# Memory attention: the residual goes from VectorE to ScalarE and GpSimd, the output product in between the next turn's context transposes

## The chip, the core and the metric

The kernel runs on one NeuronCore of a Trainium2 chip. The core has five engines with a queue of instructions each: TensorE (PE; PEld is its loading of weights), VectorE (DVE), ScalarE (ACT), GpSimd (POOL) and SyncE (SP), which here only issues transfers. They meet through semaphores alone. The metric is the device time of one execution in microseconds (us), as the median of the runs shown.

## The reference

The kernel computes four layers over x of shape 32 x 100 x 256 (b, s, d). Only the first is touched: an attention over a memory, the context of 1444 rows a batch entry, that serves as keys and as values, and in which each query keeps its 54 highest scores.

```
qkv = x @ W_qkv.T ; Q = qkv[..., :D]          # x here is the normalized x
scores = coef * einsum('bsd,bnd->bsn', Q, ctx)
scores = scores - max(scores, axis=-1)
thr = top_k(scores, 54)[0][..., -1:]
scores = where(scores < thr, -inf, scores)
att = softmax(scores, axis=-1)
x = x + einsum('bsn,bnd->bsd', att, ctx) @ W_o.T
```

Behind it come a mixture of experts, an attention with 16 heads over the same context and a gated feed-forward layer; they stay as they are.

## The kernel before

memory_attention runs one turn for each of the 32 batch entries b, in a pipeline over the engines. All is f32. The names of the tiles are those of the rows: ctx (the context, four buffers), ctxT (the context turned, in SBUF), ctr (two PSUM buffers for turning it), scores_ps and scores (the scores in PSUM and, two buffers, in SBUF), candidates and top (the search for the 54 highest), att (the weights, not divided by their sum), attT (att turned), at (two PSUM buffers for that), ov (one PSUM bank: its first 256 columns hold the mix of context rows, its last 256 the output product y), oT (the mix in SBUF), X (the running x).

**TensorE** runs in a turn b, in this order: turn_context for b + 1 (L477: 24 transposes in six groups of four, each group waits until ScalarE has emptied its ctr buffer), turn_weights for b - 1 (L499: 12 transposes in three groups over two at buffers), scores for b + 1 (L488), mix for b - 1 (L510: 24 products of the turned weights and the context; then, when ScalarE has copied the mix to oT, L515: the output product y = oT by o0T), and short_rows for b (L467: one product that counts the rows for which the short search did not do). A count above zero makes VectorE search the whole scores, which takes some 24 us more; in the profiled execution that is one turn of the 32. In a trace each f32 product shows as two matmuls.

**VectorE** runs choose(b): 48 maxima over 30 columns each (L642), eighth (L646), seven rounds of maxima and replacements over the candidates (L623 to L630), short (L649, which TensorE's L467 waits for), then the residual of the entry before, residual(b - 1) (L670: X = y * rinv + X, straight out of PSUM, behind TensorE's L515), the copy of the count (L653, behind L467), reading the count into a register and a branch (L654 to L659), att with its row sum esum (L663, 100x1444) and rinv, the reciprocal of esum (L666), for whose end it waits before the next turn's maxima.

**ScalarE** runs in a turn: the six copies ctr to ctxT (L555), the four copies at to attT (L577, L579), exp into att (L570, behind VectorE's nmax), scores_ps to scores (L561), ov to oT (L584) and the look at the mask (L566: its absolute sum). **GpSimd** only copies the queries of an entry to qb (L453). SyncE loads context and mask and stores ctxT.

The order on each engine is the order in which the code is written. Loops: TensorE's goes over four turns, VectorE's and ScalarE's over two; the first and last turns are written out. stand_alone is one increment of a semaphore that nobody waits for; it keeps two waits apart.

## Time and profile before

| | us |
|---|---|
| median of 3 runs | 3365.07 |
| lowest, highest | 3362.05, 3366.08 |
| the profiled execution, its time | 3364.57 |
| its span in the trace | 3362.8 |

| engine | busy, us | share of the span |
|---|---|---|
| TensorE, matmul | 2946.6 | 88% |
| TensorE, weight load | 1970.2 | 59% |
| VectorE | 2004.2 | 60% |
| ScalarE | 1660.3 | 49% |
| GpSimd | 581.0 | 17% |

The shares are means over all four layers. The memory attention lies between 105.25 us (the first maximum) and 771.2 us (the end of the last residual) of the span, so what a change in it does is read there: in a turn every engine comes by once, and the question is which one the others wait for.

### The profile page before, as it was taken

The page shows a single profiled execution, that of the slowest core. Times are in us where ns is not written, and L with a number is a line of the kernel's source. Part 1 is how long each engine was busy: PE and PEld are TensorE (multiplying, and loading weights), DVE is VectorE, ACT ScalarE, POOL GpSimd, SP SyncE. Part 2 cuts the span into 40 slices and gives each one's busy share as a digit, 9 for nine tenths or more (in the row PEclk, how much of TensorE's full clock was granted, in tenths as well). Part 3 has the DMA queues.
Part 4 walks back from the last instruction along what each step waited for, and adds up shares of the span by engine and source line. Part 5 has one row for each costly group of instructions (what it writes and reads, how often), then busy time and mean ns, then how long its engine had stood idle before and what let it go on. Part 6 is the DMA issues. An engine that isn't in the chain of part 4 may idle for free. (4 is left out here: it accounts for less than half of the span.)

```text
span 3362.8 us, 79612 instructions
## 1 busy us (share of the span) xinstructions
PE 2946.6 (88%) x29357; PEld 1970.2 (59%) x29357; DVE 2004.2 (60%) x5803; ACT 1660.3 (49%) x2587; POOL 581.0 (17%) x650
## 2 busy tenths in 40 slices
PE   4789969884999996899999999999999999999537
PEld 3466646663666664466666666666666666666314
DVE  3577787773245355555656565656565656566376
ACT  2344434441334342355555555555555555555447
POOL 0000000000000001432323232323232323231000
PEclk7899989985999997999999999999999999999869
DMA  2554434421001002645453535353535353534201
GB/s 61 194 192 179 174 142 189 171 106 53 9 28 31 27 28 74 146 98 133 98 135 98 135 96 136 96 137 95 138 94 138 92 140 92 140 92 106 76 14 35
DMA packets 116608, 354.73 MB, mean 105 GB/s; under 512 B 11917, under 2 KB 43545, under 8 KB 108185
## 3 DMA queue, kind: packets, MB, share of 16 engines
q1 hardware_dynamic: 116376, 351.20, 37.2%
q8 instruction: 200, 3.28, 0.4%
q14 instruction: 32, 0.25, 0.0%
HBM read 142.22 MB, written 66.98 MB: 62 GB/s over the span
## 5 line engine op out<-in xcount | busy, mean ns | idle before, releaser
L1579 DVE TENSOR_REDUCE block_max<-front 100x1 f32<-100x512 f32 (+1 forms) x1536 | 958.4, 653 | 694.4 <-PE front L1349 690.4
L1507 ACT ACTIVATE probs<-hs 128x800 f32<-128x800 f32 (+1 forms) x768 | 619.9, 837 | 100.4 <-PE hs L1385 98.5
L1349 PE MATMUL front<-k_stack,hq_stack 96*100 96x512 bf16 (+1 forms) x1536 | 511.7, 377 | 19.7 <-DVE block_max L1579 13.5
L1385 PEld LDWEIGHTS hs<-hq_stack,k_stack 99*128 99x128 bf16 x6144 | 356.0, 98 | 104.7 <-ACT probs L1507 12.5
L1556 POOL TENSOR_TENSOR k_rest<-k_rest,k_parts 128x512 f32<-128x512 f32 (+1 forms) x192 | 211.5, 1101 | 1172.4 <-ACT k_parts L1488 1171.5
L1385 PE MATMUL hs<-hq_stack,k_stack 99*128 99x100 bf16 x6144 | 404.3, 207 | 3.3 <-ACT probs L1507 2.1
L1337 PE MATMUL front<-wvT,hctxT 128*128 128x256 f32 x1536 | 382.1, 392 | 5.1 <-ACT k_rest L1486 3.7
L1332 PE MATMUL front<-hctxT,wkT 128*128 128x512 f32 (+1 forms) x768 | 357.0, 589 | 20.3 <-DMA hctxT<-context_turned 16.2
L1401 PE MATMUL hacc<-probs,values 128*17 128x100 f32 x12288 | 345.9, 251 | 6.2 <-ACT probs L1507 5.6
L1401 PEld LDWEIGHTS hacc<-probs,values 128*17 128x17 f32 x12288 | 247.1, 97 | 164.7 <-issue 136.3
L1492 ACT ACTIVATE values<-front 128x512 f32<-128x512 f32 x192 | 114.5, 597 | 461.1 <-PE front L1337 461.1
L1337 PEld LDWEIGHTS front<-wvT,hctxT 128*128 128x128 f32 x1536 | 276.3, 189 | 67.9 <-issue 29.5
L1349 PEld LDWEIGHTS front<-k_stack,hq_stack 96*100 96x100 bf16 x1536 | 161.9, 124 | 147.6 <-issue 75.2
L1486 ACT ACTIVATE k_rest<-front,bk 128x512 f32<-128x512 f32 (+1 forms) x192 | 127.2, 662 | 219.1 <-PE front L1332 182.4
L871 PE MATMUL ey<-W,hT 128*100 128x256 f32 x1024 | 226.4, 380 | 0.0
L1561 POOL TENSOR_TENSOR k_parts<-k_rest,k_parts 128x512 bf16<-128x512 f32 (+1 forms) x192 | 211.0, 1099 | 15.4
L510 PEld LDWEIGHTS ov<-attT,ctx 128*128 128x128 f32 (+1 forms) x1536 | 193.1, 200 | 22.3 <-issue 11.5
L510 PE MATMUL ov<-attT,ctx 128*128 128x100 f32 (+1 forms) x1536 | 202.8, 289 | 1.3 <-ACT attT L579 1.3
L861 PE MATMUL up<-XNT,W 128*128 (+1 forms) x512 | 186.0, 510 | 17.2 <-ACT hT L933 10.6
L871 PEld LDWEIGHTS ey<-W,hT 128*100 128x100 f32 x1024 | 169.5, 167 | 49.7 <-issue 1.4
L1332 PEld LDWEIGHTS front<-hctxT,wkT 128*128 128x128 f32 x768 | 131.9, 191 | 112.2 <-issue 101.3
L642 DVE MAX8 candidates<-scores 100x8 f32<-100x30 f32 (+1 forms) x1536 | 143.1, 174 | 63.3 <-ACT scores L561 47.5
(267 smaller groups left out, 3245.4 us busy)
## 6 DMA issues: line engine op xcount, KB each, us to landing
k_stack<-k_parts SPq DMA_DIRECT2D x384, 361.0 KB, 7.0
context_turned<-ctxT SPq DMA_DIRECT2D x32, 1444.0 KB, 5.5
hctxT<-context_turned SPq DMA_DIRECT2D x32, 1444.0 KB, 11.2
ctx<-in_ctx_dram SPq DMA_DIRECT2D x32, 1408.0 KB
mask<-in_mask_BxSxS_ff_dram SPq DMA_DIRECT2D x32, 564.1 KB
q_stacks<-q_stackT SPq DMA_DIRECT2D x32, 300.0 KB, 2.6
hq_stack<-q_stacks SPq DMA_DIRECT2D x64, 150.0 KB, 2.2
W<-in_L_ffn_w_dram SPq DMA_DIRECT2D x4, 1024.0 KB
```

The lines of the kernel that those rows point to most:

```text
L510: last = pe.matmul(ov[:, k * P:k * P + S], C[u][0:WIDTH[j], j, k * P:(k + 1) * P], attT[0:WIDTH[j], j, :], start=(j == 0), stop=(j == CHUN ...
L861: last = pe.matmul(up[n % UR][:, 0:GT], t["W1"][:, k, c, f * P:(f + 1) * P], t["XNT"][:, c, bass.ds(gi * GT, GT)], start=(c == 0), stop=(c ...
L871: last = pe.matmul(yp[m % YR][0:S, 0:D], hT[:, k, f, j * S:(j + 1) * S], t["W2"][:, k, f, :], start=(f == 0), stop=(f == FC - 1))
L1332: last = pe.matmul(r[:, 0:m], t["wkT"][:, kk, k * P:(k + 1) * P], CT[1 - u if ahead else u][:, kk, c:c + m], start=(kk == 0), stop=(kk == ...
L1337: last = pe.matmul(r[:, (j % 2) * D:(j % 2 + 1) * D], CT[1 - u if ahead else u][:, kk, j * P:(j + 1) * P], t["wvT"][:, kk, :], start=(kk = ...
L1349: last = pe.matmul(r[0:S, 0:m], QS[u][0:STACK, h, :], KS[u][0:STACK, h, c:c + m], start=True, stop=not masked)
L1385: last = pe.matmul(dst, KSF[u][:, c:c + P], QS[u][:, f * HH + h, :], start=True, stop=not masked)
L1401: last = pe.matmul(acc[z:z + VW, (a // 4) * S:(a // 4 + 1) * S], V[u][:, j, a, :], pr[v % PRS][:, h // HQ, (h % HQ) * S:(h % HQ + 1) * S], ...
L1507: act.activation(pr[v % PRS][0:WIDTH[j], :, :], sc[v % 2][0:WIDTH[j], :, 0:HQ * S], ACT.Exp).then_inc(e_done, 1)
L1556: pool.tensor_tensor(rest, rest, kparts[:, 0, k, c:c + z], ALU.subtract).then_inc(mid_done, 1)
L1561: pool.tensor_tensor(kparts[:, 2, k, c:c + z], rest, kparts[:, 1, k, c:c + z], ALU.subtract).then_inc(split_done, 1)
L1579: dve.tensor_reduce(bmax[:, h, n:n + 1], r[0:S, 0:BLOCKS[n][1]], AX.X, ALU.max).then_inc(free[i % RING], 1)
```

## The change

1. mix loses its output product and its wait for y_done. The product becomes project(b). For turn b the call project(b - 2) stands inside turn_context, behind its first group of four transposes; the three last ones stand by themselves at the end.
2. VectorE loses residual. ScalarE copies y from PSUM to a new SBUF tile, y_rows (two buffers), behind the context copies of the turn (copy_y); GpSimd multiplies the tile by rinv and adds it to X, two instructions behind its copy of queries.
3. The reciprocal goes into the next turn, behind its 48 maxima (invert), and VectorE no longer waits for its end. esum gets a second buffer.
4. Two more turns are written out in front of VectorE's and ScalarE's loops, four in front of TensorE's.

```diff
-    esum = g.sb("esum", [S, 1])
+    esum = [g.sb(f"esum{u}", [S, 1]) for u in range(2)]
+    yb = [g.sb(f"y_rows{u}", [S, D]) for u in range(2)]
...
         def _(pool):
+            def residual(b, u):
+                pool.wait_ge(y_done, b + 2)
+                stand_alone(pool, g.passed)
+                pool.wait_ge(rinv_done, b + 1)
+                stand_alone(pool, g.passed)
+                pool.tensor_scalar(yb[u][:], yb[u][:], rinv[u][:, 0:1], None, ALU.mult).then_inc(added, 1)
+                pool.wait_ge(added, b * 2 + 1)
+                pool.tensor_tensor(t["X"][:, b, :], yb[u][:], t["X"][:, b, :], ALU.add).then_inc(added, 1)
...
                     copy_queries(i, u)
+                    residual(i * 2 + u - 4, u)
...
                 for n in range(TT):
                     r = n % 2
+                    if finish is not None and n == 1:
+                        project(finish)
...
-                pe.wait_ge(y_done, b + 1)
                 for k in range(KC):
...
                 last.then_inc(pv_full, 1)
+
+            def project(b):
                 pe.wait_ge(oT_ready, b + 1)
+                pe.wait_ge(y_done, b + 1)
                 for k in range(KC):
                     last = pe.matmul(y, oT[:, k, :], t["o0T"][:, k, :], start=(k == 0), stop=(k == KC - 1))
                 last.then_inc(y_full, 1)
...
-            def turn(b, i, u):
-
-                turn_context(b + 1, i + (u + 2) // CS, (u + 2) % CS)
+            def turn(b, i, u, first=False):
+
+                turn_context(b + 1, i + (u + 2) // CS, (u + 2) % CS, None if first else b - 2)
...
+            project(B - 3)
             turn_weights(B - 2, CS - 2)
             mix(B - 2, CS - 2)
             short_rows(B - 1)
+            project(B - 2)
             turn_weights(B - 1, CS - 1)
             mix(B - 1, CS - 1)
+            project(B - 1)
...
+            def copy_y(b, u, again=True):
+                act.wait_ge(y_full, b + 1)
+                if again:
+                    stand_alone(act, g.passed)
+                    act.wait_ge(added, b * 2 - 2)
+                act.activation(yb[u][:], y, ACT.Copy).then_inc(y_done, 1)
...
                 copy_context(b + 1)
+                if again is not None:
+                    copy_y(b - 2, u, again)
...
+            def invert(b, u, again=True):
+
+                if again is None:
+                    return
+                dve.wait_ge(att_ready, b + 3)
+                stand_alone(dve, g.passed)
+                if again:
+                    dve.wait_ge(added, b * 2 - 2)
+                dve.reciprocal(rinv[u][:], esum[u][:]).then_inc(rinv_done, 1)
...
+                invert(b - 1, 1 - u, again)
                 dve.wait_ge(cand_done, b * CUTS + CUTS)
...
-                if between:
-                    between()
                 dve.wait_ge(short_full, b + 1)
...
-                dve.wait_ge(att_ready, b + 3)
-                ch.link(dve.reciprocal(rinv[u][:], esum[:]))
-
-            def residual(b, u):
-                dve.wait_ge(y_full, b + 1)
-                dve.scalar_tensor_tensor(out=t["X"][:, b, :], in0=y, scalar=rinv[u][:, 0:1], in1=t["X"][:, b, :],
-                                         op0=ALU.mult, op1=ALU.add).then_inc(y_done, 1)
```

VectorE in the loop before, from att to the next turn's maxima and eighth:

```order
L663 SCALAR_TENSOR_TENSOR att,esum<-scores,top,att 100x1444 [waits exp_done]
L665 REGISTER_ALU
L666 RECIPROCAL rinv<-esum 100x1 [waits att_ready]
L80 REGISTER_ALU
L639 REGISTER_ALU [waits topk_chain]
L642 MAX candidates<-scores 100x8 [waits scores_copied]
L642 MAX candidates<-scores 100x8 x47
L644 ISA
L646 TENSOR_REDUCE eighth<-candidates 100x1 [waits cand_done]
```

The same stretch of VectorE's loop in the changed kernel:

```order
L711 SCALAR_TENSOR_TENSOR att,esum<-scores,top,att 100x1444 [waits exp_done]
L691 MAX candidates<-scores 100x8 [waits scores_copied]
L691 MAX candidates<-scores 100x8 x47
L678 REGISTER_ALU
L681 ISA [waits att_ready]
L682 RECIPROCAL rinv<-esum 100x1 [waits scaled_added]
L694 ISA
L696 TENSOR_REDUCE eighth<-candidates 100x1 [waits cand_done]
```

The reciprocal moved from in front of the maxima to behind them, and the wait for topk_chain (for its end) is gone.

TensorE in the loop before, from the mix over the output product and the count to the next context transposes:

```order
L510 MATMUL ov<-attT,ctx 128x100 [waits y_done,at_free]
L510 MATMUL ov<-attT,ctx 128x100 x23
L515 MATMUL ov<-o0T,oT 100x256 [waits oT_ready]
L515 MATMUL ov<-o0T,oT 100x256
L467 MATMUL at<-ones,short 1x1 [waits short_ready]
L477 MATMUL ctr<-ident,ctx 128x128 [waits ctr_free0,c_in3]
L477 MATMUL ctr<-ident,ctx 128x128 x3
L477 MATMUL ctr<-ident,ctx 128x128 [waits ctr_free1]
L477 MATMUL ctr<-ident,ctx 128x128 x3
```

The same stretch of TensorE's loop in the changed kernel:

```order
L527 MATMUL ov<-attT,ctx 128x100 [waits at_free]
L527 MATMUL ov<-attT,ctx 128x100 x23
L483 MATMUL at<-ones,short 1x1 [waits short_ready]
L495 MATMUL ctr<-ident,ctx 128x128 [waits ctr_free0,c_in3]
L495 MATMUL ctr<-ident,ctx 128x128 x3
L535 MATMUL ov<-o0T,oT 100x256 [waits y_done,oT_ready]
L535 MATMUL ov<-o0T,oT 100x256
L495 MATMUL ctr<-ident,ctx 128x128 [waits ctr_free1]
L495 MATMUL ctr<-ident,ctx 128x128 x3
```

The count (L467, now L483) follows the mix at once, and the output product stands between the first and the second group of transposes.

## Rows read from the trace of the kernel before

**Rows 1.** Who waited for whom, 168.17 to 748.63: us together, times, longest

```profile
PE at L467 <- DVE short L649: 22.4, 18, 1.8
...
DVE X L670 <- PE ov L515: 6.0, 9, 1.3
```

**Rows 2.** VectorE in order of time: start, us, line, out<-in, [idle before <- releaser]

```profile
385.21 4.47 DVE L642 MAX8 candidates<-scores 100x8 f32<-100x30 f32 x48 [0.71 <-DVE rinv L666]
...
399.94 0.16 DVE L649 TENSOR_TENSOR short<-eighth,top 100x1 f32<-100x1 f32 x1
...
400.50 0.14 DVE L653 COPY short_rows<-at 1x1 f32<-1x1 f32 x1
401.72 1.72 DVE L663 SCALAR_TENSOR_TENSOR att<-scores,top,att 100x1444 f32<-100x1444 f32 x1 [1.08 <-DVEq L659]
...
403.49 0.16 DVE L666 RECIPROCAL rinv<-esum 100x1 f32<-100x1 f32 x1
403.99 4.47 DVE L642 MAX8 candidates<-scores 100x8 f32<-100x30 f32 x48 [0.33 <-DVE rinv L666]
408.60 0.24 DVE L646 TENSOR_REDUCE eighth<-candidates 100x1 f32<-100x48 f32 x1
...
418.73 0.16 DVE L649 TENSOR_TENSOR short<-eighth,top 100x1 f32<-100x1 f32 x1
```

**Rows 3.** VectorE's L649 in three more turns, in order of time

```profile
168.17 0.16 DVE L649 TENSOR_TENSOR short<-eighth,top 100x1 f32<-100x1 f32 x1
...
462.29 0.16 DVE L649 TENSOR_TENSOR short<-eighth,top 100x1 f32<-100x1 f32 x1
...
748.63 0.16 DVE L649 TENSOR_TENSOR short<-eighth,top 100x1 f32<-100x1 f32 x1
```

**Rows 4.** TensorE in order of time, 380 to 420

```profile
380.72 0.19 PE L467 MATMUL at<-ones,short 100*1 100x1 f32 x2
...
382.19 1.15 PE L477 MATMUL ctr<-ident,ctx 128*128 128x128 f32 x8 [0.25 <-ACT ctxT L555]
...
385.79 0.56 PE L499 MATMUL at<-ident,att 100*128 100x100 f32 x4 [0.25 <-ACT attT L577]
...
397.47 1.11 PE L515 MATMUL ov<-o0T,oT 128*100 128x256 f32 x4 [0.43 <-ACT oT L584]
400.15 0.19 PE L467 MATMUL at<-ones,short 100*1 100x1 f32 x2 [1.58 <-DVE short L649]
...
419.17 0.19 PE L467 MATMUL at<-ones,short 100*1 100x1 f32 x2
```

**Rows 5.** Windows of two turns' context transposes: busy (count) by engine, TensorE's clock, transfers

```profile
380.70:384.60 3.90, 3.45 (x27) 2.60 (x26) 2.43 (x5) 2.87 (x7) 0.00 (x0) 1.00 0.83 338
400.10:405.30 5.20, 5.04 (x27) 3.91 (x27) 3.75 (x20) 2.98 (x5) 0.00 (x0) 0.67 0.72 278
```

**Rows 6.** L467 and the copy of the count, where VectorE waited for it

```profile
126.50 0.19 PE L467 MATMUL at<-ones,short 100*1 100x1 f32 x2
...
126.73 0.15 DVE L653 COPY short_rows<-at 1x1 f32<-1x1 f32 x1 [6.69 <-PE at L467]
```

**Rows 7.** ScalarE in order of time, its copy of the mix

```profile
397.08 0.34 ACT L584 ACTIVATE oT<-ov 128x200 f32<-128x200 f32 x1 [3.21 <-PE ov L510]
```

**Rows 8.** VectorE and TensorE in the first turns and the last

```profile
148.84 0.48 DVE L670 SCALAR_TENSOR_TENSOR X<-ov,rinv,X 100x256 f32<-100x256 f32 x1 [3.25 <-PE ov L515]
...
150.77 1.72 DVE L663 SCALAR_TENSOR_TENSOR att<-scores,top,att 100x1444 f32<-100x1444 f32 x1 [1.40 <-DVEq L659]
...
748.23 2.03 PE L515 MATMUL ov<-o0T,oT 128*100 128x256 f32 x4 [0.43 <-ACT oT L584]
...
750.42 0.48 DVE L670 SCALAR_TENSOR_TENSOR X<-ov,rinv,X 100x256 f32 x1 [1.63 <-PE ov L515]
```

**Rows 9.** GpSimd by line and shape: count, busy us, mean ns, idle before

```profile
L1556 POOL TENSOR_TENSOR k_rest<-k_rest,k_parts 128x512 f32<-128x512 f32 x128 | 148.4, 1159 | 1078.9 <-ACT k_parts L1488 1078.3 <-POOL k_parts L1561 0.5
...
L1559 POOL CAST k_parts<-k_rest 128x512 bf16<-128x512 f32 x128 | 78.3, 612 | 21.5 <-POOL k_rest L1556 21.5
```

More of the change, by code:

```diff
@@ L406, in memory_attention @@
     at_full, at_free, pv_full, oT_ready = g.sem("at_full"), g.sem("at_free"), g.sem("pv_full"), g.sem("oT_ready")
-    y_full, y_done = g.sem("y_full"), g.sem("y_done")
+    y_full, y_done, added, rinv_done = g.sem("y_full"), g.sem("y_done"), g.sem("scaled_added"), g.sem("rinv_done")
     ct_out = g.sem("ct_out")
@@ L453, in copy_queries @@
                 pool.tensor_copy(qb[u][:], t["QT"][:, :, bass.ds((i * 2 + u) * S, S)]).then_inc(qb_full, 1)
+            def residual(b, u):
[6 more added lines that the diff above has]
+                pool.tensor_tensor(t["X"][:, b, :], yb[u][:], t["X"][:, b, :], ALU.add).then_inc(added, 1)
             for u in range(2):
                 copy_queries(0, u)
-            with pool.Fori(1, PAIRS) as i:
+            for u in range(2):
+                pool.wait_ge(s_full, u + 1)
+                copy_queries(1, u)
+            with pool.Fori(2, PAIRS) as i:
                 for u in range(2):
@@ L460, in _ @@
                     copy_queries(i, u)
+                    residual(i * 2 + u - 4, u)
+            for b in range(B - 4, B):
+                residual(b, b % 2)
         @block.tensor
@@ L467, in short_rows, with turn_context @@
                 pe.matmul(short_sum, short[:], t["ones"][0:S, 0:1], start=True, stop=True).then_inc(short_full, 1)
-            def turn_context(b, i, u):
+            def turn_context(b, i, u, finish=None):
                 pe.wait_ge(c_in[u], (i + 1) * 32)
@@ L533, in _ @@
             short_rows(0)
-            with pe.Fori(0, B // CS - 1) as i:
+            for u in range(CS):
+                turn(1 + u, 0, u, u == 0)
+            with pe.Fori(1, B // CS - 1) as i:
                 for u in range(CS):
@@ L589, in _, with turn @@
             act.sem_inc(att_ready, 2)
-            def turn(b, i, u):
+            def turn(b, i, u, again=True):
                 copy_context(b + 1)
+                if again is not None:
+                    copy_y(b - 2, u, again)
                 copy_weights(b - 1, 1 - u)
@@ L604, in _ @@
             look(0, 0, 0)
-            with act.Fori(0, PAIRS - 1) as i:
+            for n in range(4):
+                turn(1 + n, (1 + n) // 2, (1 + n) % 2, (None, False, False, True)[n])
+            with act.Fori(2, PAIRS - 1) as i:
                 for n in range(2):
                     turn(i * 2 + 1 + n, i + n, 1 - n)
+            copy_y(B - 3, 1)
             copy_weights(B - 2, 0)
@@ L611, in _ @@
             look(B - 1, PAIRS - 1, 1)
+            copy_y(B - 2, 0)
             copy_weights(B - 1, 1)
             copy_mix(B - 1)
+            copy_y(B - 1, 1)
         @block.vector
@@ L618, in _ @@
             SEARCH = 2 * ROUNDS - 1
-            LINKS = 1 + SEARCH + 1 + SEARCH + 1
+            LINKS = 1 + SEARCH + 1 + SEARCH
             def search(row, rest, early=None):
@@ L633, in negate_max, with choose @@
                 dve.tensor_scalar(nmax[:], top[:, 0:1], -1.0, None, ALU.mult).then_inc(nmax_ready, 1)
-            def choose(b, u, between=None):
+            def invert(b, u, again=True):
[6 more added lines that the diff above has]
+                dve.reciprocal(rinv[u][:], esum[u][:]).then_inc(rinv_done, 1)
+            def choose(b, u, again=True):
                 ch.loop(b, 0, LINKS)
@@ L663, in choose @@
                 dve.scalar_tensor_tensor(out=att[:], in0=sc[u][:], scalar=top[:, CLIP_K - 1:CLIP_K], in1=att[:],
-                                         op0=ALU.is_ge, op1=ALU.mult, accum_out=esum[:]).then_inc(att_ready, 1)
-                dve.wait_ge(att_ready, b + 3)
-                ch.link(dve.reciprocal(rinv[u][:], esum[:]))
-            def residual(b, u):
-                dve.wait_ge(y_full, b + 1)
-                dve.scalar_tensor_tensor(out=t["X"][:, b, :], in0=y, scalar=rinv[u][:, 0:1], in1=t["X"][:, b, :],
-                                         op0=ALU.mult, op1=ALU.add).then_inc(y_done, 1)
-            dve.sem_inc(y_done, 1)
-            choose(0, 0)
-            choose(1, 1, lambda: residual(0, 0))
-            with dve.Fori(1, PAIRS) as i:
+                                         op0=ALU.is_ge, op1=ALU.mult, accum_out=esum[u][:]).then_inc(att_ready, 1)
+            dve.sem_inc(y_done, 1)
+            choose(0, 0, None)
+            choose(1, 1, False)
+            choose(2, 0, False)
+            choose(3, 1)
+            with dve.Fori(2, PAIRS) as i:
                 for u in range(2):
-                    b = i * 2 + u
-                    choose(b, u, lambda: residual(b - 1, 1 - u))
-            residual(B - 1, 1)
+                    choose(i * 2 + u, u)
+            invert(B - 1, 1)
 def route(g, t, w):
```

## The prediction

> **What bounds the kernel now.** Only memory_attention changes, so I read that stage: 32 turns, one for each b. First the list of who waited for whom [rows 1]. TensorE's count of short rows (L467) waited 18 times for VectorE's L649, 22.4 us together, and VectorE's residual (L670) waited 9 times for TensorE's output product (L515), 6.0 us. The two engines meet once a turn and each is late at times. Next, VectorE in order of time [rows 2]. From L649 at 399.94 to L649 at 418.73 is 18.79 us, all of it VectorE's own chain: 0.56 to the copy of the count, 2.99 to the reciprocal, 0.50 to the 48 maxima, 4.61 to L646, 10.13 to the next L649. Where the loop goes round, the pause behind the reciprocal is 0.71 in place of 0.33, so such a turn takes 19.17. The mean floor is 18.98. The real periods, by L649 at 168.17, 418.73, 462.29 and 748.63 [rows 2, 3]: 13 take 250.56 us (19.27 each) and 15 take 286.34 us (19.09 each), together 536.90 for 28. Floor plus the 6 us of lateness is all of it (28 x 18.98 = 531.4). VectorE is therefore the bound and TensorE a close second.
>
> Then TensorE [rows 4]. From L467 at 380.72 to the end of L515 at 397.47 + 1.1 is 17.8 us. It then waits 1.58 us for VectorE, and the turn behind that wait, 400.15 to 419.17, takes 19.02 and comes late. The clock tells why [rows 5]: the context transposes at 380.7 had the full clock (1.00, the 2.4 GHz level) and fill a window of 3.9 us; those at 400.1, behind the idle time, had a mean of 0.67, that is mostly the 1.2 GHz level, and fill 5.2.
>
> **The change, part by part.** (1) The residual leaves VectorE. Its 0.40 us (start to start) is mostly not a gain: the copy of the count needs TensorE's L467, which starts 0.21 us behind L649 (399.94, 400.15) [rows 2, 4], and the copy can follow L467 by 0.23 [rows 6]. So 0.56 becomes 0.44 to 0.45: 0.11 us a turn where TensorE waits, 0.40 where VectorE does.
>
> (2) The reciprocal moves behind the next turn's 48 maxima. The maxima then need nothing of this turn's last instruction and can start where the reciprocal did (403.49): 0.50 us less, and at the loop's end, where the branch can be taken while the 1.72 us instruction still runs, 0.88 less. The reciprocal itself falls into the 0.15 us pause between the last maximum and L646; I charge 0.10 (bounds 0 and 0.3). VectorE's turn: 0.45 + 2.99 + 0 + 4.61 + 0.10 + 10.13 = 18.28, in both kinds of turn. If the branch is not hidden the mean is 18.47.
>
> (3) The output product moves from the end of TensorE's turn to behind the first four of the next turn's 24 transposes. The 0.43 us wait for oT [rows 4] goes. The product itself, 1.05 us from start to next start by its row of 1.11, is hidden little where it goes: the transposes already wait 0.25 us for each pair of ScalarE's copies (the row at 382.19: eight transposes in some 1.1) [rows 4], and with four transposes and one copy taken at 0.55 each and 0.1 to 0.15 for a hop, I count two such waits with the product as without it. So about 1.05 is paid there. The wait for y_done no longer stands in front of the mix, where it never was late.
>
> (4) ScalarE copies y (100x256) between the context copies and the copies of the turned weights. TensorE's third group of weight transposes already waits 0.25 us for the first of those copies (385.79) [rows 4], so all of the new copy shows there. A copy of 128x200 out of the same tile takes 0.34 us [rows 7]; I take 0.30, bounds 0.2 and 0.5. TensorE's fast turn: 17.8 - 0.43 + 0.30 = 17.7, still 0.6 under VectorE's 18.28.
>
> (5) GpSimd scales and adds. Its rows for 512 columns are 1.16 us with two inputs and 0.61 with one [rows 9], so 0.6 and about 0.4 here, once in 18 us on an engine that is idle, and nobody waits for it in the loop: its result is asked for two turns later.
>
> **Lateness that is left.** TensorE idles 0.6 us in front of L467, not 0.9 to 1.6 plus the 0.43. I expect fewer turns at the low clock, but each costs more: the moved product now lies in the slow stretch, where it takes 2.03 us, not 1.11 (748.23) [rows 8]. Such a turn takes 17.7 + 1.2 (19.02 - 17.8) + 0 to 0.9 = 18.9 to 19.8, late by 0.6 to 1.5. I take one turn in three at 1.0: 28 x 0.33 = 9.2 us, against 6.0 now.
>
> **Sum.** 28 periods: 28 x 18.28 + 9.2 = 521.0, against 536.9: -15.9. First turn: VectorE waited 3.25 us for L515 [rows 8]; L467 now comes 1.05 + 0.43 us earlier, the copy 0.23 behind it and not 0.40 behind a residual that itself starts 0.11 late, and 0.4 goes behind it: about -2.2. The turn with the full search: L467 came at 419.17 behind L649 at 418.73, plus 0.40: -0.6, and 0.8 at its end: -1.4. Last turn: L649 at 748.63, L670 at 750.42, so the copy at 750.82; it needs only 0.45: -1.7. At the very end ScalarE's copy (0.35), GpSimd's two (1.0) and the hops between replace one 0.48 us instruction: +1.1. Turns 2 and 3 are now written out. L663 stands behind a pause of 1.40 us in such a turn, against 1.08 in the loop (150.77, 401.72) [rows 2, 8]; some 0.45 for each, +0.9. Total -15.9 - 2.2 - 1.4 - 1.7 + 1.1 + 0.9 = -19.2. The profiled execution took 3364.57 us (span 3362.8), 0.5 under the median of 3365.07, so 3345.4 by it and 3346 by the median.
>
> **Rivals.** *No lateness.* With idle of only 0.6 us TensorE keeps its clock throughout: 9.2 us less, 3337. For it: the turns behind no wait had the full clock. Against: TensorE has other short idle times in each turn. The Trainium skill, "TensorE: Matmul & The Clock Gate", section "What's actually happening", says that activity releases the throttle; by that rule less idle would lean this way, and the windows of rows 5 agree in direction, 1.00 and 0.67.
>
> *Alternation stays.* Every second turn is slow with the product inside it at 2.03 us, 1.5 late: 28 x 0.75 = 21 us in place of 9.2, so 3358. For it: that is the pattern of now.
>
> *Slower: TensorE's turn becomes the bound.* If ScalarE's copy of y costs 0.5 and the low clock catches the start of nearly every turn, each takes 17.9 + 1.2 + 0.5 = 19.6 instead of the 18.61 of the sum (521.0 / 28): +27.7, 3374. It decides from a mean turn of 19.3 (18.61 plus 19.2/28). Against: a late TensorE doesn't wait at L467, and turns behind no wait were fast.
>
> *GpSimd in VectorE's way.* If GpSimd's add held up L663 by its 0.6 us each turn, 30 x 0.6 = 18 us would go back: 3364. But it follows ScalarE's copy, some 5.5 us behind L467, when VectorE is at its maxima, and L663 begins 1.6 behind L467. The Trainium skill, "SBUF — State Buffer", section "Who interferes with whom", says that GpSimd and VectorE share one pair of ports under an exclusive lock; by that rule the add and an instruction with two SBUF inputs such as L663 would exclude each other, and no row of before shows it.
>
> *The change does less than it says.* If the maxima don't start earlier without the reciprocal, only the 0.11 a turn is left (28 x 0.11 = 3.1), with some 2 us at the ends: 3360.
>
> **Chances.** Forecast 3346 (own range 3341 to 3352) 0.55; no lateness 0.12; alternation 0.22; TensorE bound 0.05; GpSimd 0.03; less than it says 0.03. Range 3336 to 3360. A change of 0.2% is 6.7 us and about what a measurement of this kernel can tell from none, the border being 3358.3: the alternation case lies on it and is split. Faster 0.55 + 0.12 + 0.11 = 0.78, same 0.11 + 0.06 = 0.17, slower 0.05.
>
> **What would show it.** VectorE's line: L649 to L649 of 18.2 to 18.4 in turns where TensorE waits; the first maximum directly behind the accumulator read; the copy of the count 0.45 behind L649. TensorE's line: L467 directly behind the mix, waits of about 0.6 for L649, three weight transposes held up by 0.5 to 0.6. ScalarE's copy of y near 0.35. GpSimd's pair under the maxima. I am wrong if VectorE's turn stays above 18.6 with TensorE waiting, if TensorE's fast turn exceeds 18.3, or if the low clock shows in more than half of the turns.

## The result, and the profile after

| | before | after |
|---|---|---|
| median in the session in which both ran, us | 3364.6 | 3323.65 |
| lowest, highest | 3362.05, 3366.08 | 3321.2, 3326.41 |
| span of the profiled execution | 3362.8 | 3319.4 |
| mean granted clock of TensorE | 0.942 | 0.951 |

The ratio is 0.9879 (95% interval 0.9862 to 0.9896): 1.2% faster, 41 us by the medians and 43.4 by the two spans. The forecast was 3346, 3336 to 3360. The sign was right and the size was not: the change brought twice what was forecast, and the time lies below the range. The profiled execution of the changed kernel was the fastest of its four (3321.2), so the spans differ by 2 us more than the medians; the mean granted clocks of the other three, 0.949 to 0.950, are close to its own.

**The engines meet, and who waits.** The list of who waited for whom, after, 168 to 711 us (line of the waiting instruction, its releaser, us together, times, longest):

```profile
PE at L483 <- DVE short L699: 18.1, 28, 1.8
...
DVE short_rows L701 <- PE at L483: 9.0, 28, 1.3
```

Before, TensorE's count waited in 18 turns, and in 9 VectorE waited for TensorE [rows 1]. Now the count waited 28 times in the 29 turns of this window; the one turn in which it did not is the late one (the 1.8 us are those of the last turn, behind the loop). VectorE's 9.0 us are 0.28 a turn for the round trip L699, L483, L701, which these turns all pay, and 1.3 in the late turn. So VectorE's own chain is the bound in nearly every turn.

**VectorE's chain.** After, VectorE in order of time (start, us, line, out<-in, [idle before <- releaser]):

```profile
165.00 0.16 DVE L699 TENSOR_TENSOR short<-eighth,top 100x1 f32<-100x1 f32 x1
...
399.80 0.16 DVE L699 TENSOR_TENSOR short<-eighth,top 100x1 f32<-100x1 f32 x1
...
441.60 0.16 DVE L699 TENSOR_TENSOR short<-eighth,top 100x1 f32<-100x1 f32 x1
...
567.17 0.16 DVE L699 TENSOR_TENSOR short<-eighth,top 100x1 f32<-100x1 f32 x1
567.62 0.14 DVE L701 COPY short_rows<-at 1x1 f32<-1x1 f32 x1 [0.28 <-PE at L483]
568.85 1.72 DVE L711 SCALAR_TENSOR_TENSOR att<-scores,top,att 100x1444 f32<-100x1444 f32 x1 [1.09 <-DVEq L707]
570.50 0.08 DVE L711 DVE_READ_ACCUMULATOR att<-scores,top,att 100x1 f32 x1
570.50 4.47 DVE L691 MAX8 candidates<-scores 100x8 f32<-100x30 f32 x48
574.89 0.14 DVE L682 RECIPROCAL rinv<-esum 100x1 f32<-100x1 f32 x1
575.11 0.24 DVE L696 TENSOR_REDUCE eighth<-candidates 100x1 f32<-100x48 f32 x1
...
585.11 0.16 DVE L699 TENSOR_TENSOR short<-eighth,top 100x1 f32<-100x1 f32 x1
...
710.64 0.16 DVE L699 TENSOR_TENSOR short<-eighth,top 100x1 f32<-100x1 f32 x1
...
730.18 2.06 DVE L257 BATCH_NORM_STATS2 stats_b<-X  x6 [15.83 <-PEq L414]
```

From L699 at 567.17 to L699 at 585.11 is 17.94 us, where the forecast had 18.28. Step by step: 0.45 to the copy of the count (0.45), 2.88 to the first maximum (2.99), 4.61 to the reduction (4.61 + 0.10), 10.00 to the next L699 (10.13). Turns in both halves of the loop take 17.92 to 17.96; the loop's end costs nothing any more. The periods by L699: 234.80 for 13 and 269.04 for 15, together 503.84 for 28. That is 28 x 17.94 = 502.3 and 1.5 us more: 1.04 in one late turn, and 0.56 in the two turns that are now written out (18.23 and 18.21). Before it was 28 x 18.98 = 531.4 and 5.5 of lateness [rows 2, 3]. The 33.1 us that the 28 periods gave are thus 29.1 of chain and 4.0 of the rest.

**TensorE.** After, TensorE in order of time: a turn at the low clock, one at the full clock, and the last product:

```profile
345.15 0.19 PE L483 MATMUL at<-ones,short 100*1 100x1 f32 x2 [0.68 <-DVE short L699]
345.80 0.69 PE L495 MATMUL ctr<-ident,ctx 128*128 128x128 f32 x4 [0.46 <-issue]
346.29 1.91 PE L535 MATMUL ov<-o0T,oT 128*100 128x256 f32 x4
...
567.39 0.19 PE L483 MATMUL at<-ones,short 100*1 100x1 f32 x2 [0.66 <-DVE short L699]
567.51 0.66 PE L495 MATMUL ctr<-ident,ctx 128*128 128x128 f32 x4
568.00 1.03 PE L535 MATMUL ov<-o0T,oT 128*100 128x256 f32 x4
568.86 1.04 PE L495 MATMUL ctr<-ident,ctx 128*128 128x128 f32 x8
570.15 1.15 PE L495 MATMUL ctr<-ident,ctx 128*128 128x128 f32 x8 [0.25 <-ACT ctxT L580]
571.50 0.68 PE L495 MATMUL ctr<-ident,ctx 128*128 128x128 f32 x4 [0.20 <-ACT ctxT L580]
572.11 0.91 PE L517 MATMUL at<-ident,att 100*128 100x100 f32 x8
573.38 0.56 PE L517 MATMUL at<-ident,att 100*128 100x100 f32 x4 [0.36 <-ACT attT L602]
...
725.88 1.11 PE L535 MATMUL ov<-o0T,oT 128*100 128x256 f32 x4 [0.43 <-ACT oT L609]
```

Its turn without the wait at L483 is 17.24 us, 17.3 to 17.7 at the loop's end; 17.7 was forecast. Most turns begin behind 0.6 to 0.7 us of idle time (0.2 to 1.0 in all but the late one), and in all but one the clock stays. That one stood behind 0.68 us, no more than its neighbours, so the idle time alone does not tell which turn is low. The windows of the context transposes of the turns at 345.15 and 567.39, and of the stage's end (us, busy of PE, PEld, DVE, ACT, POOL, then TensorE's granted clock, transfers, share and GB/s; 1.00 is the 2.4 GHz level, 0.50 the one of 1.2):

```profile
345.20:349.10 3.90, 3.44 (x16) 2.74 (x17) 2.63 (x13) 1.64 (x4) 0.00 (x0) 0.64 0.92 318
567.50:571.40 3.90, 3.55 (x26) 2.77 (x24) 2.69 (x13) 3.11 (x7) 0.00 (x0) 1.00 0.88 297
710.70:730.10 19.40, 13.49 (x70) 10.99 (x70) 2.14 (x5) 3.08 (x10) 3.49 (x4) 0.70 0.00 0
```

I took such a window, from 0.1 to 3.9 us behind each count, for the 28 turns of both executions. Before, 12 had a mean clock under 0.95; after, one has, that of 345.15. Before, the wait in front of the count was 1.28 to 1.80 us in 12 turns, and 9 of these had the low clock, against 3 of the 16 others. In the text below "low stretches" are such windows. The same count over all 14 traces of this document: 34 of the 59 turns behind a wait of 1.2 us or more were low, and 13 of the 333 behind a shorter one. A long wait makes the low clock frequent, not certain: with 12 such waits each, 9 were low in the kernel before and 4 in run 3.

**The stage's end** is slow in both. The same window before:

```profile
748.70:771.80 23.10, 17.47 (x70) 14.02 (x68) 3.00 (x7) 3.06 (x8) 0.00 (x0) 0.50 0.00 1
```

**ScalarE and GpSimd**, after, in order of time, in a turn and at the end:

```profile
572.56 0.38 ACT L616 ACTIVATE y_rows<-ov 100x256 f32<-100x256 f32 x1
572.82 0.90 ACT L602 ACTIVATE attT<-at 128x400 f32<-128x400 f32 x2
...
573.36 0.92 POOL L460 TENSOR_SCALAR y_rows<-y_rows,rinv 100x256 f32<-100x256 f32 x1 [11.96 <-ACT y_rows L616]
574.47 0.72 POOL L462 TENSOR_TENSOR X<-y_rows,X 100x256 f32 x1 [0.18 <-POOL y_rows L460]
...
727.11 0.38 ACT L616 ACTIVATE y_rows<-ov 100x256 f32<-100x256 f32 x1 [1.28 <-PE ov L535]
727.80 0.92 POOL L460 TENSOR_SCALAR y_rows<-y_rows,rinv 100x256 f32<-100x256 f32 x1 [12.17 <-ACT y_rows L616]
728.80 0.72 POOL L462 TENSOR_TENSOR X<-y_rows,X 100x256 f32<-100x256 f32 x1
```

**Where the 43.4 us of the spans lie:**

| stretch | before | after | difference | forecast |
|---|---|---|---|---|
| first maximum to L699 of turn 2 | 62.92 | 59.16 | -3.8 | -2.2 |
| 28 periods | 536.90 | 503.84 | -33.1 | -15.9 and +0.9 |
| the turn with the full search | 43.56 | 41.80 | -1.8 | -1.4 |
| last L699 to the next stage's first statistics | 23.20 | 19.54 | -3.7 | -1.7 and +1.1 |
| all the rest | 2696.2 | 2695.1 | -1.2 | 0 |

The +0.9 is what the forecast added for turns 2 and 3, which are now written out; L711 of both stands behind L699 of turn 2, so it belongs to the 28 periods.

### The profile page after: what moved, and what is told of

It reads as the page before. It is cut to its first block and busy times, and to the rows that moved or that the text cites. A ratio compares the mean times of both kernels' runs of the same rounds, so it can differ in the third digit from the quotient of the medians.

```text
span 3319.4 us, 79693 instructions
## 1 busy us (share of the span) xinstructions
PE 2912.7 (88%) x29357; PEld 1952.9 (59%) x29357; DVE 1985.8 (60%) x5771; ACT 1665.2 (50%) x2619; POOL 633.4 (19%) x714
## 5 line engine op out<-in xcount | busy, mean ns | idle before, releaser
L1427 PEld LDWEIGHTS hs<-hq_stack,k_stack 99*128 99x128 bf16 x6144 | 356.0, 98 | 104.8 <-ACT probs L1549 12.5
```

The costliest lines, as they stand in the source:

```text
L1427: last = pe.matmul(dst, KSF[u][:, c:c + P], QS[u][:, f * HH + h, :], start=True, stop=not masked)
```

## The experiments

The change has three parts: the reciprocal (R), the residual (S: copy of y, scale, add) and the output product's place (P). The first runs take parts away or make one alone; two others test whether TensorE's idle time matters by itself, and the last four press on the new bound. Lines are those of the changed kernel unless a run is said to start from the one before. In the expectations T1 and T2 are two theories; each says which. The runs were made in four sessions, in which the kernel before took 3362.65 (runs 1, 2, 5, 6), 3363.74 (3, 7, 8, 9), 3363.95 (4, 10, 11) and 3364.72 us (12). A difference of 1 or 2 us between the times of two sessions says nothing.

### 1. The reciprocal back in front of the maxima

```diff
-                invert(b - 1, 1 - u, again)
...
                                          op0=ALU.is_ge, op1=ALU.mult, accum_out=esum[u][:]).then_inc(att_ready, 1)
+                invert(b, u, again)
+                dve.wait_ge(rinv_done, b + 1)
+                stand_alone(dve, g.passed)
```

> The changed kernel with the reciprocal back in front of the next turn's 48 maxima, and VectorE waiting for its end; all else as changed. Theory 1 (VectorE's own chain of 17.94 us is what bounds a turn): the chain grows by the 0.50 between reciprocal and maxima, the 0.11 by which the maxima now start with the accumulator read, and 0.37 where the loop goes round, to 18.55 and 18.92, mean 18.74: 28 x 0.80 = 22 us, 3346. Theory 2 (TensorE's clock is most of the surplus over my forecast): TensorE's wait for the short rows grows from 0.65 to 1.4 us, context transposes fall to the low clock in about half of the turns, those turns take 19.0 or more and come late: 3352 to 3356.

3359.8 us, ratio 0.9991 (0.9981 to 1.0). VectorE in order of time:

```profile
576.47 0.08 DVE L710 DVE_READ_ACCUMULATOR att<-scores,top,att 100x1 f32 x1
576.78 0.16 DVE L682 RECIPROCAL rinv<-esum 100x1 f32<-100x1 f32 x1 [0.23 <-DVE att L710]
577.27 4.47 DVE L691 MAX8 candidates<-scores 100x8 f32<-100x30 f32 x48 [0.33 <-DVE rinv L682]
581.99 0.24 DVE L695 TENSOR_REDUCE eighth<-candidates 100x1 f32<-100x48 f32 x1 [0.25 <-DVE candidates L691]
...
596.50 3.65 DVE L691 MAX8 candidates<-scores 100x8 f32<-100x30 f32 x39 [0.71 <-DVE rinv L682]
```

36 of the 41 us are gone (38 by the ratios, 0.9991 against 0.9879), more than either theory said. The turn is 18.85 and 19.24: 0.31 us from the accumulator read to the reciprocal, where the kernel before has 0.12 (403.37 to 403.49), and 4.72 in place of 4.61 from the first maximum to the reduction. These 0.30 of extra waits for VectorE's own semaphores are more than what the residual's going gave, so the 36 is an upper bound of R's share. The low stretches were 10 of 28, yet few turns came late, as TensorE's 17.24 leaves 1.6 us of room under 18.85: here the low clock costs little.

The Trainium skill, "Perfetto Trace Analysis", section "Per-engine timelines", says that an engine pushes its semaphore only when its bytes are acknowledged, which is the end the profiler shows, and that the value must then spread. By that rule an instruction that waits for the last one of its own engine pays a gap each time. The rows agree: 0.23, 0.33 and 0.25 here, none in front of the maxima in the changed kernel.

### 2. The reciprocal alone

The kernel before with `invert` behind the maxima, two esum buffers and a wait for rinv in front of the residual; nothing else.

```diff
+                if between:
+                    invert(b - 1, 1 - u)
                 dve.wait_ge(cand_done, b * CUTS + CUTS)
...
-                dve.wait_ge(att_ready, b + 3)
-                ch.link(dve.reciprocal(rinv[u][:], esum[:]))
```

> The kernel before with one edit: the reciprocal behind the next turn's 48 maxima. VectorE's chain 18.79 - 0.61 = 18.18 in both kinds of turn; TensorE's fast turn stays 17.8 with the 0.43 idle in it. Theory 1: TensorE waits 0.4 us, keeps its clock, 28 x (18.98 - 18.18) = 22 and the 6 us of lateness go: 3337. Theory 2 (the idle time ahead of the product brings the low clock): turns of 19.0 in about every second turn come 0.8 late, 3346 to 3350.

3337.23 us, 0.992 (0.9904 to 0.9937), as T1 said: R alone gives 25.4 us under the 3362.65 of its session, 27 by the ratio. VectorE in order of time:

```profile
577.74 0.16 DVE L656 TENSOR_TENSOR short<-eighth,top 100x1 f32<-100x1 f32 x1
...
581.27 4.47 DVE L647 MAX8 candidates<-scores 100x8 f32<-100x30 f32 x48
...
595.89 0.16 DVE L656 TENSOR_TENSOR short<-eighth,top 100x1 f32<-100x1 f32 x1
```

VectorE's turn is 18.15 to 18.18, though each fourth is 0.4 late and two more are 0.8 and 1.5 late; its 28 periods are 512.39. The low stretches fell from 12 to 2, though nothing was changed on TensorE. A shorter chain on VectorE means less idle time for TensorE (0 to 0.7 us in front of the count), and so also fewer slow turns.

### 3. The residual alone

Runs 1 and 5 together: R and P undone, S kept (diffs there).

> Only the hand-off of the residual: the product back at the end of TensorE's turn and the reciprocal back in front of the maxima, the copy, scale and add with ScalarE and GpSimd. VectorE's chain as in the run with the reciprocal back, 18.85 and 19.24; TensorE's fast turn 17.93. Theory 1: within 6 us of the run with the reciprocal back (3359.8) and of the kernel before: 3357 to 3366, so that the hand-off alone gives nothing. Rival (the hand-off carries part of the gain): 3352 or less.

3363.9 us, 1.0001 (0.9992 to 1.0011), T1's case. S alone gives nothing. VectorE's turn is 18.85 and 19.24 as in run 1, 0.07 longer than before where the residual went: what it gained was a little less than the 0.30 of the waits that run 1 has.

### 4. The product alone

R undone as in run 1, and the residual on VectorE, behind the maxima (run 6).

> The changed kernel with the reciprocal back in front of the maxima and the residual back on VectorE (behind the maxima, where it reads PSUM): of the change only the new place of the output product stands. T1 (the product's place pays nothing by itself while VectorE's chain has its old length): VectorE 18.85 to 19.05 and 19.25 to 19.45 a turn as in the run with the reciprocal alone put back, plus up to 0.2 for the residual, no turn much late, 3360 to 3368 us. T2 (the 0.43 us that leave TensorE's turn pay by themselves, by fewer late turns at the old 18.3): 3340 to 3352.

3355.3 us, 0.9974 (0.9963 to 0.9984): 8.7 us, between the two theories and said by neither. VectorE's turn stayed at 18.81 and 19.18, and the 28 periods fell only from 536.90 to 532.92, by the lateness that is gone. The rest, 6 us, lies at the stage's end: 17.17 us from the last L699 in place of 23.20. (The difference of the spans is 9.2.) The window there, in this run:

```profile
744.90:762.00 17.10, 12.28 (x76) 10.05 (x74) 3.17 (x7) 4.15 (x9) 0.00 (x0) 0.89 0.00 0
```

The same mix and product ran at a mean clock of 0.89 here, at 0.50 before and at 0.70 after. Nothing covers them there, so the clock is paid in full. Why it stood higher here no run shows; each of these is the end of one traced execution, so how much of the 6 us belongs to P is open. The 0.2 that I charged for the residual behind the maxima wasn't there either: from the first maximum to the reduction is 4.77 us, against 4.72 in run 1, so a 0.47 us instruction cost 0.05.

### 5. The product back at the end of the turn

```diff
-                    if finish is not None and n == 1:
-                        project(finish)
...
                 mix(b - 1, u)
+                project(b - 1)
                 short_rows(b)
```

> The changed kernel with the output product back at the end of TensorE's turn, behind the wait for the copied mix; the residual stays with ScalarE and GpSimd, the reciprocal behind the maxima. TensorE's fast turn should be 17.24 - 0.81 + 1.04 + 0.43 = 17.9 us, just inside VectorE's 17.94. Theory 1 (VectorE's chain): no more than 6 us lost, 3324 to 3330. Theory 2 (moving the product is what keeps TensorE in time and its clock high): TensorE late in many turns, low clock back, 3337 or more.

3330.27 us, 0.9902 (0.9885 to 0.9918), the top of T1's range: P is worth 6.6 us on top of the rest, 7.7 by the ratios. The two intervals overlap a little, though no execution of the one kernel reached into those of the other (3328.11 or more, 3326.41 or less), so the sign is safe and the size is not. VectorE's turn is the same 17.94; TensorE's is 17.93 to 18.37, each fourth turn comes 0.4 late, and the one behind the full search 2.0 late. No stretch was low: TensorE had hardly any idle time in front of the count, at most 0.25 us. The 28 periods are 506.94, 3.1 more than with P; the profiled spans differ by 10.5, of which 1.8 lie ahead of turn 2, 2.7 at the stage's end (at a mean clock of 0.58) and 2.8 outside the stage. In the loop P buys room, not clock.

### 6. The residual back on VectorE, out of PSUM, behind the maxima

```diff
+            def residual(b, u):
+                dve.wait_ge(y_full, b + 1)
+                stand_alone(dve, g.passed)
+                dve.wait_ge(rinv_done, b + 1)
+                dve.scalar_tensor_tensor(out=t["X"][:, b, :], in0=y, scalar=rinv[u][:, 0:1], in1=t["X"][:, b, :],
...
                 invert(b - 1, 1 - u, again)
+                if again is not None and again != 0:
+                    residual(b - 2, u)
```

> The changed kernel with the residual on VectorE again, one instruction straight out of PSUM, but behind the 48 maxima and the reciprocal, for the entry two turns back; ScalarE and GpSimd do no part of it. Theory 1: VectorE's chain grows by 0.40 to 0.48, to about 18.37: 28 x 0.43 = 12 us, less 1.1 at the end of the stage, 3334 to 3336. Rival (handing the residual to ScalarE and GpSimd gives nothing by itself, only where it stood did): 3322 to 3326.

3333.35 us, 0.9906 (0.989 to 0.9923), just under T1's range: S is worth 9.7 us once R and P are there, 9.1 by the ratios, of which the 28 periods (509.88) give 6.0. Here too the intervals overlap a little and the executions do not. By mechanism it is less than T1 counted a turn (18.14, +0.20 and not +0.43), with two late turns and a slower end beside it. TensorE's turn became 17.13: ScalarE's copy of y costs 0.11.

### 7. and 8. An unused product on TensorE, in the kernel before

One (run 7) or two (run 8) products of 256 columns into a bank that is free, behind the mix; nobody reads them.

```diff
                 mix(b - 1, u)
+                for _ in range(1):
+                    pe.matmul(at[1][0:S, 0:D], oT[:, 0, :], t["o0T"][:, 0, :], start=True, stop=True)
                 short_rows(b)
```

> The kernel before with one product more a turn on TensorE (256 columns, about 0.5 us, its result unused), between the output product and the count of short rows. VectorE's floor is the same, 28 x 18.97 = 531.1 us. Theory 1 (TensorE's idle time ahead of the count lowers its clock, and the turns behind it then come late): the wait shrinks from 0.9 to 1.6 us to 0.4 to 1.1, fewer than 5 of 28 context stretches run at the low clock and the 6 us of lateness mostly go: 3357 to 3363, not slower in spite of 16 us more work. Rival (the low clock has nothing to do with that wait): lateness grows by 0.5 in each late turn, 3368 or more.

> As the run with one product more, with two (about 1.04 us). TensorE's fast turn is 18.9 us, 0.1 to 0.25 under VectorE's 18.79 and 19.15. Theory 1: no low clock at all, lateness 0.1 to 0.5 in single turns, most where TensorE's loop goes round: 3360 to 3366. Rival: lateness 1 us in half of the turns, 3375 or more.

3355.99 us with one (0.9976, 0.9966 to 0.9985) and 3355.93 with two (0.9976, 0.9966 to 0.9985). The kernel got 8 us faster with more work in it, below T1's ranges (3357 to 3363 and 3360 to 3366) and far from the rivals' 3368 and 3375. The list of waits from 168 to 748 us, with one:

```profile
PE at L467 <- DVE short L651: 16.3, 23, 1.1
...
DVE X L672 <- PE ov L515: 1.4, 3, 0.9
```

The longest wait of the count fell from 1.8 to 1.1 us, VectorE's waiting from 6.0 us to 1.4, and the low stretches from 12 to 2. TensorE's turn rose from 17.86 to 18.29, under VectorE's 18.8 to 19.2, so it hid; the 28 periods are 532.40 where the floor is 531.4. Of the 8.7 us between the two profiled spans these give 4.5. Another 5.3 came at the stage's end, at a mean clock of 0.71, and why it was higher there is open as in run 4. With two, TensorE's 18.72 keeps the clock in all but one stretch, but now each fourth turn is 0.3 late, and the 28 periods are 533.62: what the clock gives, the work begins to take. So what made turns late in the kernel before was TensorE's idle time of 1.3 to 1.8 us, through the clock, and not its work: its work grew by 0.43 us a turn, and the lateness fell from 5.5 us to 1.0.

The Trainium skill, "TensorE: Matmul & The Clock Gate", section "What's actually happening", says that the throttled state is the default and that activity releases it. These two runs agree with the direction of that rule: 12, 2 and 1 low stretches with 0, 1 and 2 added products.

### 9. Ten of the next turn's maxima between the count's copy and its read

After the change VectorE's largest pause is 1.09 us in front of L711, in which it reads the count and takes a branch. The next turn's scores are there by then.

```diff
+                copied = dve.tensor_copy(count[:], short_sum)
+                ch.put(copied)
+                if more:
+                    maxima(b + 1, 1 - u, 0, 10)
+                ch.taken()
...
                 rows = dve.value_load(count[:].bitcast(U32), min_val=0, max_val=2 ** 31 - 1)
```

> The changed kernel with 10 of the next turn's 48 maxima between the copy of the count and its reading into a register, where VectorE is idle for 1.08 us. If the sequencer reads the count and branches while the maxima run, VectorE's turn falls by about 0.9 to 17.0, TensorE's 17.24 to 17.7 becomes the bound, and the weights come no later: 28 x 0.6 = 17 us less than the changed kernel, 3307. If the reading waits for the maxima, as it stands behind them in the queue, nothing is gained and att only comes 0.9 later, with TensorE waiting for nothing: 3322 to 3326.

3311.11 us, 0.9837 (0.982 to 0.9853): 12.5 us under the changed kernel, near the first theory's 3307. VectorE in order of time:

```profile
576.19 0.14 DVE L708 COPY short_rows<-at 1x1 f32<-1x1 f32 x1 [0.28 <-PE at L483]
576.31 1.01 DVE L689 MAX8 candidates<-scores 100x8 f32<-100x30 f32 x10
577.72 1.72 DVE L722 SCALAR_TENSOR_TENSOR att<-scores,top,att 100x1444 f32<-100x1444 f32 x1 [0.40 <-issue]
```

The pause is 0.40 with 1.01 us of work in it. Most turns are 17.3 to 17.6. The two engines are now nearly level: in 17 of the 28 turns TensorE still waits 0.07 to 0.38 us for VectorE, and in five its count comes 0.2 to 0.55 us late.

### 10. Fourteen of them

> The changed kernel with 14 instead of 10 of the next turn's maxima between VectorE's copy of the count and the read of it. T1 (with 10 of them TensorE's turn of 17.3 to 17.6 is already the bound): VectorE's pause in front of the first copy of the weights loses its last 0.4 us, VectorE then waits for the scores product instead, and the time is 3306 to 3311 us, next to nothing under the 3311 of the run with 10. T2 (VectorE is still the bound): 0.4 us in 28 turns, 11 us less, 3300. T3 (14 maxima reach past the point at which the count is known, so the weights are copied later and TensorE's third group waits): 3312 to 3320.

3300.83 us, 0.9808 (0.9792 to 0.9825), the fastest of all. This looks like T2, and is not: the two profiled spans differ by 7.8 us, of which the 28 periods give 4.1 (488.73 and 484.60) and the stage's end 2.6 (22.01 and 19.38), and the intervals of the two ratios overlap. The pause in front of L722 is gone, and VectorE waits 0.47 for the count instead (rows under run 12). With fourteen TensorE is the bound: its count waits for L706 in only three of the 28 turns, 0.14 us at most. With ten it was not yet, or only in some turns (run 9). So T1 had the bound right for fourteen and too early for ten, and its "next to nothing" was 4 us short.

### 11. The product in two halves, and the copy of y behind the copies of the weights

From run 10; these are two edits at once.

```diff
-                    if finish is not None and n == 1:
-                        project(finish)
+                    if finish is not None and n in (1, 3):
+                        project(finish, (n // 2,))
...
+                copy_weights(b - 1, 1 - u)
                 if again is not None:
                     copy_y(b - 2, u, again)
-                copy_weights(b - 1, 1 - u)
```

> The run with 14 early maxima, and two changes on the engine that is then thought to bound, TensorE: the output product in two halves, behind the first and the third group of the context's transposes instead of one piece, and ScalarE's copy of y behind its copies of the weights. T1 (TensorE bounds, and its waits for ScalarE's copies of some 0.2 to 0.5 us a turn are covered by the halves): turns of 17.0 instead of 17.3, 28 x 0.3 = 8 us less than the run with 14, some 3300. T2 (the bound is VectorE, or the waits only move): within 2 us of the run with 14.

3310.95 us, 0.9838 (0.982 to 0.9856): 10 us slower than run 10, where neither theory had a loss. TensorE's turn is 17.53, as it now waits some 0.7 us (0.72 at 579.82) for ScalarE's copy in front of the third group of context transposes, where run 10 does not wait. That fits the first half being too short to cover that copy, which the whole product covered; no run makes one of the two edits alone.

### 12. ScalarE's look at the mask in front of the copy of the mix

From run 10. The look (1.40 us and 0.19) stands between the copy of the mix and the context copies, and ScalarE idles 4.5 us just ahead of them.

```diff
                 copy_scores(b + 1, 1 - u)
+                look(b, i, u)
                 copy_mix(b - 1)
-                look(b, i, u)
```

> The run with 14 early maxima, and on ScalarE the look at the mask (1.6 us) in front of the copy of the mix instead of behind it, where ScalarE stands idle 4.5 us. In the run with 14, ScalarE's six copies of the context start behind that look, some 0.7 us after the first group of transposes is there, and TensorE's later groups wait for them. T1 (that queue on ScalarE bounds the turn of 17.38): 0.3 to 0.6 us a turn less, 28 x 0.45 = 12.6, some 3288 us (3284 to 3293). T2 (the bound is TensorE's own work or VectorE's chain): 3299 to 3303, as with 14 alone.

3304.59 us, 0.982 (0.9803 to 0.9836), the same as run 10. Run 10 and then run 12, three engines in order of time:

```profile
571.62 0.15 DVE L708 COPY short_rows<-at 1x1 f32<-1x1 f32 x1 [0.47 <-PE at L483]
571.74 1.37 DVE L689 MAX8 candidates<-scores 100x8 f32<-100x30 f32 x14
573.12 3.82 ACT L580 ACTIVATE ctxT<-ctr 128x512 f32<-128x512 f32 x6
573.26 1.72 DVE L722 SCALAR_TENSOR_TENSOR att<-scores,top,att 100x1444 f32<-100x1444 f32 x1
```

```profile
572.55 0.60 ACT L580 ACTIVATE ctxT<-ctr 128x512 f32<-128x512 f32 x1 [0.74 <-PE ctr L495]
573.85 1.09 ACT L580 ACTIVATE ctxT<-ctr 128x512 f32<-128x512 f32 x2 [0.70 <-PE ctr L495]
574.50 0.82 PE L495 MATMUL ctr<-ident,ctx 128*128 128x128 f32 x5 [0.25 <-ACT ctxT L580]
```

The copies start 0.57 us sooner and then stand idle for TensorE: the queue on ScalarE was there but it was not the bound, and the 28 periods changed by 0.6 us (484.60, 483.99). T1 falls. What is left as the bound is TensorE's turn of 17.2 to 17.5, its own work and its short waits for ScalarE's copies out of the two ctr buffers. How much of it those waits are is read from the rows and was not tested by a run.

**All parts together** (medians, us, with how many of the 28 stretches were low):

| R | S | P | time | low |
|---|---|---|---|---|
| | | | 3364.6 | 12 |
| | S | | 3363.9 | 5 |
| | | P | 3355.3 | 11 |
| | S | P | 3359.8 | 10 |
| R | | | 3337.2 | 2 |
| R | | P | 3333.4 | 2 |
| R | S | | 3330.3 | 0 |
| R | S | P | 3323.65 | 1 |

Without R the residual stands in another place or with other waits than in the kernel before, so the upper rows are some us unsure as parts of a sum. R carries the change, though the title names only the other two parts: some 26 us alone, at most 36 with them. S and P are worth some 9 and 7 us on top of it, and alone 0 and 9.

## Why the prediction was wrong

**Right:** the bound (VectorE's chain, TensorE second), and these places. The copy of the count 0.45 behind L699; the first maximum directly behind the accumulator read (both at 570.50); the loop's branch hidden, so that both kinds of turn are equal; waits of 0.6 to 0.7 us at L483; the reciprocal as the larger part of the chain's gain (run 2); GpSimd's pair under the maxima.

**The step that failed is the sum of the 28 periods, -15.0 (-15.9, and +0.9 for the turns written out) against a measured -33.1,** in two terms of about equal weight, VectorE's chain and the lateness.

*VectorE's chain, forecast 18.28, measured 17.94: 9.5 us.* Three small sizes, all taken on the careful side. The reciprocal was charged 0.10 (bounds 0 and 0.3): it costs 0, as 4.61 us from the first maximum to the reduction is what it was without it [rows 2]. The 2.99 from the count to the next work was measured up to the reciprocal, which waited for the accumulator; a maximum need not wait and starts with the accumulator read, at 2.88. And 10.13 was the search in one kind of turn; from the first maximum over the candidates to nmax it takes 0.84 us in one kind (the turn from 399.94 to 418.73) and 0.71 in the other, and after the change 0.72 in all, so 10.00. Together 0.34 us a turn.

*Lateness, forecast 9.2 us, measured 1.0: 8.2 us.* (The turns written out cost 0.56 and not 0.9.) The mechanism, idle time that lowers the clock and a slow turn that then comes late, was right and its frequency was not. One turn in three was to fall to the low clock, at 17.7 + 1.2 + 0 to 0.9 and 0.6 to 1.5 late. The one that did, at 345.15, took 19.0 us with the product at 1.91 and came 1.26 late. But it is 1 of 28, not 9. The wait in front of the low turn that I read was 1.58 [rows 4], and had I laid all 28 waits beside their clocks, the 3 low stretches of 16 behind the shorter waits would have stood there, 5 of 28; I took one in three. Even that is above the 0 to 2 of 28 in the eight other traces without such long waits, so a single low turn here may be a little lucky, but not by much. Runs 7 and 8 show the link by adding work. The other size here, TensorE's fast turn of 17.7, came out at 17.24: the copy of y in ScalarE's queue holds up the third weight group by 0.11 (1.27 us from the first group's start at 572.11 to the third at 573.38, 1.16 before; run 6) and not by 0.30, so that the wait there is 0.36 and not 0.5 to 0.6. Most of the rest is that the product takes 0.86 us to the next start in its new place (568.00 to 568.86) and not the 1.05 of its old one. The two waits for ScalarE's copies stayed as I had counted them, 0.25 and 0.20; the second, before:

```profile
383.53 1.17 PE L477 MATMUL ctr<-ident,ctx 128*128 128x128 f32 x8 [0.20 <-ACT ctxT L555]
```

*The ends, the turn with the full search among them, forecast -4.2, measured -9.2.* Ahead of turn 2, the copy of the count in turn 1 came 2.6 us earlier (-2.2 forecast), and the 1.1 that VectorE's shorter chain gives from there to L699 of turn 2 was in no term. In the last turn, ScalarE's copy, GpSimd's two and the hops cost more than my +1.1 (the copy starts at 727.11 and the statistics at 730.18, 3.1 us for what was one 0.48 us instruction), but the mean clock over that stretch was 0.70 and not 0.50: 3.7 us less altogether. I never priced the clock there, though a stage's end is where nothing hides it: it took 17.2 to 24.2 us in the runs above. Why it differs from trace to trace stays open.

*GpSimd.* The scale takes 0.92 (0.4 was the estimate) and the add 0.72 (0.6). It cost nothing: they run at 573.36 to 575.19, when VectorE is at its maxima, and the 48 still take 4.47 us. The rival in which the add holds up L711 did not come true because the two never met, 568.85 to 570.57 against 573.36: whether they exclude each other no run here shows.

**The rivals.** *No lateness* (3337, at 0.12) was the nearest, and with the measured chain it would have given 3327. *Alternation* and *TensorE the bound* fell by the windows and by the waits. *The change does less than it says* fell with the first maximum, which did start earlier. *Slower than before* had no support in any run. The range was too narrow below: its lower end, 3336, was the sum without lateness and with every other size at its cautious value, so that no other size could err to the good side.

## What to carry to other kernels

Price a chain by what each instruction waits for, not by the gap that stood there: an instruction that needs nothing of its predecessor starts with it, and a small one slipped in front of a wait can be free. Where two engines meet once a turn and one idles, ask at which granted clock it works behind the idle time, since the shortening of the other engine's chain pays twice. And when sizes are taken on the careful side, the range must reach to what they are worth when they are all zero.

## What the runs showed that I had not expected

- More work made the kernel faster: an unused product of 0.4 us a turn on TensorE, 8 us less (run 7). In its trace 12 low stretches became 2, worth 4.5 us, and the stage's end ran at a higher clock, 5.3 us.
- The stage's end, with the same products on TensorE each time, took 17.2 us at a granted clock of 0.89 (run 4), 19.5 at 0.70 (the changed kernel, with the residual's three steps behind it) and 23.2 at 0.50 (the kernel before).
- VectorE starts the next independent instruction together with the accumulator read (both at 570.50), and a pause behind 48 small instructions takes a reciprocal for 0, or a 0.47 us instruction for 0.05 (run 4).
- VectorE's read of a value and branch, a pause of 1.09 us, ran under ten queued maxima to 0.40 and under fourteen to none (runs 9 and 10): the changed kernel with these takes 3301 us, 1.9% under the kernel before.
- GpSimd's scale of 100x256 by a value for each row took 0.92 us, longer than its add of two such tiles, 0.72.
